# Last layer of a graph network: the x half of the final product moved into the scatter loop, and three partial sums turned straight into one PSUM bank

## The edit

- In the loop, `last_merge` uses bank 4 alone and waits until R(t - 1) has been copied, so that bank 5 is free for x.
- Each of the 49 iterations takes one block of x: VectorE copies it to T_block, TensorE turns it into bank 5 (slot of the first batch), ScalarE copies it to XT_block (after R of the first batch), TensorE multiplies it with W_upper (slot of the third batch), VectorE adds the product to the block of X in place (end of the iteration). VectorE waits ahead of the loop until x has been stored for the window loads.
- In the tail, the loads for groups 0 and 1 are issued table by table, as soon as that table's scatters have landed. TensorE turns all three sums of a block into the same place in PSUM, accumulating, which makes the reduction; a buffer SG is free when they are turned. ScalarE copies one bank pair. TensorE makes the one product with W_lower, with two bank pairs in turn. VectorE multiplies it with the inverse degree and adds X in one instruction per block. TensorE's order: turn group g + 1, then the product of g. Its loop over the groups is written out.

```diff
-            for j in range(TABLES):
-                sp.wait_ge(scattered[j], 16 * len(range(j, STEPS * BATCH, TABLES)))
-            def load_sums(g):
-                if g >= 2:
-                    sp.wait_ge(sums_used, g - 1)
...
+            for t in sorted(range(TABLES), key=lambda t: (STEPS * BATCH - 1 - t) // TABLES * TABLES + t):
+                sp.wait_ge(scattered[t], 16 * len(range(t, STEPS * BATCH, TABLES)))
+                for g in range(2):
+                    load_sums(g, t)
+            for g in range(2, GROUPS):
+                sp.wait_ge(turned[4], BLOCKS + g - 1)
                 for t in range(TABLES):
...
+                    load_sums(g, t)
...
+            def block_turned(n):
+
+                act.wait_ge(turned[4], n + 1)
+                nc.scalar.copy(XT_block, bank(5)[:, 0:P]).then_inc(acc_set[4], 1)
...
                     if s == 0:
                         if not start:
-                            evacuate_r(i - 1, 1, 1, t - 1, 1, 5)
+                            evacuate_r(i - 1, 1, 1, t - 1, 1, 4)
                     else:
-                        evacuate_r(i, (s - 1) % 2, (s - 1) // 2, t - 1, (s - 1) % 2, 4 + (s - 1) % 2)
+                        evacuate_r(i, (s - 1) % 2, (s - 1) // 2, t - 1, (s - 1) % 2, 4)
+                    if s == 1:
+                        block_turned(i - MIXED // 4)
...
             def evacuate_last(g):
-                act.wait_ge(turned[4], g + 1)
-                act.wait_ge(product[4], g)
-                nc.scalar.copy(XT_end, bank(2, 2)[:, 0:SPAN])
-                nc.scalar.copy(HT_end, bank(4, 2)[:, 0:SPAN]).then_inc(acc_set[4], 1)
+                act.wait_ge(turned[4], BLOCKS + g + 1)
+                if g >= 2:
+                    act.wait_ge(product[4], BLOCKS + g - 1)
+                nc.scalar.copy(HT_end[g % 2], bank(2 + 2 * (g % 2), 2)[:, 0:SPAN]).then_inc(acc_set[4], 1)
...
+            def take_block(n):
+
+                dve.sem_inc(gate["dve"], 1)
+                nc.vector.tensor_copy(T_block, x_block(n)).then_inc(tx_ready, 1)
+
+            def block_product(n):
+
+                dve.wait_ge(product[4], n + 1)
+                dve.sem_inc(gate["dve"], 1)
+                nc.vector.tensor_tensor(x_block(n), x_block(n), bank(5)[:, P:2 * P], ALU.add).then_inc(product_read[4], 1)
+
+            dve.wait_ge(t_stored[3], 16 * UNITS)
             with dve.Fori(MIXED // 4, ITERATIONS) as i:
+                take_block(i - MIXED // 4)
                 for s in range(4):
                     last_spread(i, s, i * 4 + s, s % 2)
-
-            def mean_rows(g):
...
+                block_product(i - MIXED // 4)
+            dve.wait_ge(product_read[4], BLOCKS)
...
-                nc.vector.tensor_tensor(rows[:], D, x_group(g), ALU.add).then_inc(product_read[4], 1)
-                dve.wait_ge(product_read[4], g + 1)
+                for j in range(GROUP):
+                    n = g * GROUP + j
+                    last = nc.vector.scalar_tensor_tensor(rows[:, j, :], bank(6 * (g % 2), 2)[:, j * P:(j + 1) * P],
+                                                          per_degree[:, n:n + 1], X[:, n, :], ALU.mult, ALU.add)
+                last.then_inc(product_read[4], 1)
...
                 if not (type(t) is int and t < 2):
-                    pe.wait_ge(r_ready, t if type(t) is int and t < MIXED else t - 1)
+                    pe.wait_ge(r_ready, t)
...
+            def turn_block(n):
+
+                pe.wait_ge(tx_ready, n + 1)
+                if not (type(n) is int and n == 0):
+                    pe.wait_ge(product_read[4], n)
+                nc.tensor.transpose(bank(5)[:, 0:P], T_block, ident[:]).then_inc(turned[4], 1)
+
+            def block_product(n):
+
+                pe.wait_ge(acc_set[4], n + 1)
+                mm(bank(5)[:, P:2 * P], XT_block, WL[:, 0, :], start=True, stop=True).then_inc(product[4], 1)
...
                     if not (start and s == 0):
-                        last_merge(t - 1, (s + 1) % 2, 4 + (s + 1) % 2)
+                        last_merge(t - 1, (s + 1) % 2, 4)
+                    if s == 0:
+                        turn_block(i - MIXED // 4)
+                    if s == 2:
+                        block_product(i - MIXED // 4)
...
+            def turn_sums(g):
+                pe.wait_ge(sums_in[g % 2], (g // 2 + 1) * (16 * TABLES))
+                if g >= 2:
+                    pe.wait_ge(acc_set[4], BLOCKS + g - 1)
                 for j in range(GROUP):
-                    nc.tensor.transpose(bank(2, 2)[:, j * P:(j + 1) * P], T_end[:, j, :], ident[:])
-                    last = nc.tensor.transpose(bank(4, 2)[:, j * P:(j + 1) * P], TX[:, j, :], ident[:])
+                    for t in range(TABLES):
+                        last = mm(bank(2 + 2 * (g % 2), 2)[:, j * P:(j + 1) * P], SG[g % 2][:, t, j * P:(j + 1) * P],
+                                  ident[:], start=(t == 0), stop=(t == TABLES - 1), is_transpose=True)
                 last.then_inc(turned[4], 1)
...
+            def last_product(g):
+                pe.wait_ge(acc_set[4], BLOCKS + g + 1)
+                if g >= 2:
+                    pe.wait_ge(product_read[4], BLOCKS + g - 1)
                 for j in range(GROUP):
...
+                    last = mm(bank(6 * (g % 2), 2)[:, j * P:(j + 1) * P], HT_end[g % 2][:, j * P:(j + 1) * P], WL[:, 1, :],
+                              start=True, stop=True)
                 last.then_inc(product[4], 1)
+
+            pe.wait_ge(product_read[4], BLOCKS)
+            turn_sums(0)
+            for g in range(GROUPS):
+                if g + 1 < GROUPS:
+                    turn_sums(g + 1)
+                last_product(g)
```

More of the change, by code:

```diff
@@ L171, in gnn_program @@
         Y = [in_space((8 + n) * UNIT * P, UNIT, P) for n in range(2)]
-        T_end, TX, A_end, B_end = (acc[:, (1 + n) * SPAN:(2 + n) * SPAN].rearrange("p (a b) -> p a b", b=P)
-                                   for n in range(4))
-        XT_end, HT_end = (acc[:, (5 + n) * SPAN:(6 + n) * SPAN] for n in range(2))
+        A_end, B_end = (acc[:, (1 + n) * SPAN:(2 + n) * SPAN].rearrange("p (a b) -> p a b", b=P) for n in range(2))
+        HT_end = [acc[:, (3 + n) * SPAN:(4 + n) * SPAN] for n in range(2)]
+        T_block, XT_block = (acc[:, 5 * SPAN + n * P:5 * SPAN + (n + 1) * P] for n in range(2))
         repeats = dst_low[:, 0:CHUNKS]
@@ L528, in _, with load_sums @@
                     load_last(i, b)
-            for j in range(TABLES):
-                sp.wait_ge(scattered[j], 16 * len(range(j, STEPS * BATCH, TABLES)))
-            def load_sums(g):
-                if g >= 2:
-                    sp.wait_ge(sums_used, g - 1)
-                for t in range(TABLES):
[L537 to L542, removed]
+            def load_sums(g, t):
+                rows = sums_d[t][0:NODES, :].rearrange("(b p) d -> p b d", p=P)
+                sp.dma_start(SG[g % 2][:, t, :].rearrange("p (a b) -> p a b", b=P),
+                             rows[:, g * GROUP:(g + 1) * GROUP, :]).then_inc(sums_in[g % 2], 16)
+            for t in sorted(range(TABLES), key=lambda t: (STEPS * BATCH - 1 - t) // TABLES * TABLES + t):
[4 more added lines that the diff above has]
+                sp.wait_ge(turned[4], BLOCKS + g - 1)
+                for t in range(TABLES):
+                    load_sums(g, t)
             for b in range(2):
@@ L881, in _ @@
                 last_iteration(i, False)
-            evacuate_r(ITERATIONS - 1, 1, 1, STEPS - 1, 1, 5)
+            evacuate_r(ITERATIONS - 1, 1, 1, STEPS - 1, 1, 4)
             def evacuate_last(g):
-                act.wait_ge(turned[4], g + 1)
-                act.wait_ge(product[4], g)
-                nc.scalar.copy(XT_end, bank(2, 2)[:, 0:SPAN])
-                nc.scalar.copy(HT_end, bank(4, 2)[:, 0:SPAN]).then_inc(acc_set[4], 1)
+                act.wait_ge(turned[4], BLOCKS + g + 1)
+                if g >= 2:
+                    act.wait_ge(product[4], BLOCKS + g - 1)
+                nc.scalar.copy(HT_end[g % 2], bank(2 + 2 * (g % 2), 2)[:, 0:SPAN]).then_inc(acc_set[4], 1)
             def finish(g):
@@ L1165, in statistics @@
                 nc.vector.tensor_scalar(var[z][:], mv[z][:, :, 1], EPS, None, ALU.add).then_inc(var_ready[s], 1)
-            D = blocks_of(bank(0, 2))
             dve.wait_ge(cleared, 2)
@@ L1380, in last_spread @@
                                         ).then_inc(l_eq, 1)
+            def take_block(n):
[6 more added lines that the diff above has]
+            dve.wait_ge(t_stored[3], 16 * UNITS)
             with dve.Fori(MIXED // 4, ITERATIONS) as i:
+                take_block(i - MIXED // 4)
                 for s in range(4):
                     last_spread(i, s, i * 4 + s, s % 2)
-            def mean_rows(g):
[L1388 to L1397, removed]
+                block_product(i - MIXED // 4)
+            dve.wait_ge(product_read[4], BLOCKS)
             def result(g):
-                dve.wait_ge(product[4], g + 1)
```

(36 more changed lines are left out.)

2 lines of the change are left out of this document (removed).

## The program it belongs to

```python
msgs = edge_val[:, None] * x[edge_dst]
h1 = segment_sum(msgs, edge_src, num_segments=n)
degree = segment_sum(edge_val, edge_src, num_segments=n)
h1 = h1 / (degree[:, None] + 1e-06)
h = concatenate([x, h1], axis=1)
out = h @ W
x = layernorm(x + out)
```

## Where the time went without the edit

| | us |
|---|---|
| median of three timed runs | 6098.09 (6089.16 to 6102.29) |
| profiled execution | 6088.35 |
| its span, first to last instruction | 6086.2 |
| POOL busy in the span | 4466.4 (73%) |
| TensorE busy | 3896.8 (64%) |
| VectorE busy | 2951.8 (48%) |
| ScalarE busy | 1055.9 (17%) |
| mean granted TensorE clock | 0.668 of full |

### One profiled run, no edit

One profiled execution on the slowest core, in us unless ns is written; L12 is line 12 of the kernel. 1 busy time (PEld: TensorE's weight loads), 2 busy tenths in 40 slices (PEclk: granted clock), 3 DMA queues, 4 the chain that ended last, 5 costly groups with the idle time before them and its releaser, 6 DMA issues.

```text
span 6086.2 us, 84731 instructions
## 1 busy us (share of the span) xinstructions
PE 3896.8 (64%) x19812; PEld 3163.1 (52%) x19814; DVE 2951.8 (48%) x6773; ACT 1055.9 (17%) x3224; POOL 4466.4 (73%) x4182
## 2 busy tenths in 40 slices
PE   3344334656566555555557999999876666666664
PEld 3333334556556543333346777777654444444443
DVE  6555556555555555555565555555551111111114
ACT  2222223100000010000002111111452222222222
POOL 7777776677777767777774777777258888888884
PEclk6666666666665665555558999999975555555556
DMA  5111112111111221111124555555245555555554
GB/s 160 53 53 53 53 52 61 52 52 52 52 52 52 58 59 53 53 53 53 53 63 129 156 157 160 159 157 157 58 72 70 73 71 70 70 71 72 70 70 103
DMA packets 553910, 484.96 MB, mean 80 GB/s; under 512 B 101177, under 2 KB 480441, under 8 KB 553858
## 3 DMA queue, kind: packets, MB, share of 16 engines
q0 software_dynamic: 226304, 272.90, 22.4%
q1 hardware_dynamic: 321170, 208.24, 11.6%
q10 hardware_dynamic: 6384, 3.21, 0.2%
HBM read 399.56 MB, written 84.39 MB: 80 GB/s over the span
## 4 chain that ended last, share of the span: by engine, by line
DMA 31%; POOL 29%; issue 17%; PE 15%; DVE 4%; ACT 3%; ACTq 1%; DVEq 0%; POOLq 0%; another core or an unknown queue 0%; SPq 0%
POOL space L563 25%; DMA sums<-R,RX 16%; DMA space<-table,IX 8%; PE ps L1482 8%; POOL sums L602 4%; DMA space<-in_x,IX 4%; DMA space<-table_p,IX 3%; ACT space L650 2%; PE ps L1619 1%; PE ps L1628 1%; DVE acc L1029 1%; PE ps L1609 1%; PE ps L1514 1%; PE ps L1660 1%; PE ps L1672 1%
## 5 line engine op out<-in xcount | busy, mean ns | idle before, releaser
L563 POOL DMA_INDIRECT space<-table,IX x1664 | 1583.5, 952 | 577.5 <-issue 514.7
L1482 PE MATMUL ps<-space 128*128 128x128 f32 x4992 | 1139.9, 421 | 1098.0 <-ACT space L650 556.9
L1482 PEld LDWEIGHTS ps<-space 128*128 128x128 f32 x4992 | 1066.2, 324 | 1166.5 <-issue 871.5
L602 POOL DMA_INDIRECT sums<-R,RX x832 | 1294.1, 1555 | 399.6 <-issue 211.6
L1029 DVE TENSOR_TENSOR acc<-acc,ps 128x128 f32 x2496 | 717.0, 287 | 896.7 <-PE ps L1482 638.1
L563 POOL DMA_INDIRECT space<-table_p,IX x832 | 787.3, 946 | 306.8 <-issue 258.1
L563 POOL DMA_INDIRECT space<-in_x,IX x832 | 789.1, 948 | 258.5 <-issue 253.0
L1746 PE MATMUL ps<-Mw,ET 128*128 128x128 f32 x1664 | 420.2, 432 | 477.4 <-ACT Mw L855 470.7
L1378 DVE TENSOR_TENSOR ET<-ps,srcF 128x512 f32<-128x512 f32 x196 | 135.6, 692 | 1112.9 <-PE ps L1746 1107.1
L1746 PEld LDWEIGHTS ps<-Mw,ET 128*128 128x128 f32 x1664 | 361.5, 320 | 535.2 <-ACT Mw L855 397.4
L628 ACT COPY IX<-srcI 128x8 int32 (+1 forms) x418 | 81.3, 195 | 2716.8 <-DMA space<-table,IX 1976.8
(11 more groups left out here) (215 smaller groups left out, 5164.8 us busy)
## 6 DMA issues: line engine op xcount, KB each, us to landing
space<-in_edge_attr_t SPq DMA_DIRECT2D x104, 512.0 KB
space<-table_q SPq DMA_DIRECT2D x832, 64.0 KB
space<-table_x SPq DMA_DIRECT2D x832, 64.0 KB, 2.0
space<-table,IX POOLq DMA_INDIRECT x1664, 2.5
space<-in_x,IX POOLq DMA_INDIRECT x832, 2.5
space<-table_p,IX POOLq DMA_INDIRECT x832
sums<-R,RX POOLq DMA_INDIRECT x832, 3.3
sums<-zeros SPq DMA_DIRECT2D x30, 320.0 KB
```

Of the source, the lines that this page charges most:

```text
L563: pool.indirect_dma_start(G[b][:, j, :], None, table, bass.IndirectOffsetOnAxis(ap=IX[b][:, j:j + 1].bitcast(u32), axis=0),).then_inc(gath ...
L602: pool.indirect_dma_start(sums_d[table], bass.IndirectOffsetOnAxis(ap=RX[q % 2][:, j:j + 1].bitcast(u32), axis=0), R[q % 2][:, j, :], None ...
L1482: last = mm(bank(2 * b, 2)[:, j * P:(j + 1) * P], rows[:, j, :], O[b][:, j, :], start=True, stop=True)
```

## Measured

New time over old: 0.9978, so close to no change.

| | before | after |
|---|---|---|
| median of 13 timed runs each, us | 6092.61 (6087.52 to 6102.29) | 6079.21 (6076.45 to 6081.88) |
| ratio, 95% interval | | 0.9978 (0.9970 to 0.9985) |
| profiled execution's span, us | 6086.2 | 6078.8 |
| start of the last scatter, us | 5996.2 | 6004.2 |
| from there to the end of the span ("tail" below), us | 90.0 | 74.6 |

The kernel is 13.4 us faster. The two profiled spans differ by 7.4 only, because in this execution the stages that the change leaves alone came out later: the first scatter of the last layer starts at 4398.5 before and at 4402.8 after, and the last batch that POOL had to wait for at 4540.8 and 4548.3. From that batch to the last scatter it is 1455.4 and 1455.9 us. A second profile of the kernel before had a tail of 87.4, so the tail gives 13 to 15 us, which is the gain within what one execution differs from the next.

What follows compares the result with a forecast made beforehand. POOL's scatters bound the loop, 7.43 us a batch, and VectorE the tail, 8.55 us a group. The tail ends 25.9 us earlier, less 1.5 for clock and 0.5 for entry: 24 us, forecast 6073, range 6062 to 6091.

Steps and rivals of the forecast that it cites:

- The loop is POOL's and covers the x work: Last layer's scatter loop: POOL's 7.43 us a batch hides the x work, under 0.7 us per iteration on any engine.
- One merge bank costs nothing: Loop: merge(t+1) waits until ScalarE has copied R(t) out; 4.7 us are spare, cost 0.
- The entry, +0.5 us: Loop's entry: first block's transpose stands ahead of merge(12), where POOL waits for ScalarE; +0.2 to +0.6 us, taken +0.5.
- The early loads bring nearly nothing: Tail's start: loads issued before the last scatter lands gain nearly nothing; group 0 complete at 6006.2, bounds 6004.5 and 6008.
- The turns of groups 0 and 1: Tail: TensorE's transposes from 6006.2 to 6010.7 and to 6013.2, half clock first, releasing the loads of groups 2 and 3.
- From there to the end: Rest of the tail: loads and stores at 6.2 us a group, then last products, statistics, normalising and store; end 6060.3.
- DMA at 6.2 us a group is late next: Tail with TensorE at full clock: a group's loads take 4.7 us and its store 1.55, so DMA sets the pace.
- What would show it: Signs: 700 scatters in 1300 us; tail 59 to 63 us from landing; DMA busy 6012 to 6040; clock 1.0 from second group.
- Rival A: Tail stays at 1.2 GHz, TensorE binds with 7.5 us a group: 13.0 us earlier, 6085; chance 0.12.
- Rival B: Loop: VectorE's copies hold POOL up, at most 0.49 us 49 times; gain 0 to 19, taken 12, 6086; chance 0.07.
- Rivals C and D: C: single merge bank and hand-overs slow loop, 6123, chance 0.05. D: stores delay loads or loop keeps gain, 6095, 0.06.

Runs made afterwards that it cites:

- with the rings open: Changed kernel with ScalarE's copy of group g + 2 ahead of normalising g, and four output buffers instead of two: tail 67.5 us, time 6070.5 us, ratio 0.9963.

## Review

### Why the prediction was right, and where it was not

The time, 6079, lies in the range and on the side that was forecast, but the gain is 13.4 us where the forecast said 24. That the time is only 6 us off is partly luck: the forecast took its 24 us from a start of 6097, where thirteen runs of the kernel before gave 6092.6. Point by point:

- *The loop is POOL's and covers the x work*: right, within the 1 to 2 us said above. 1455.9 us against 1455.4, and the run without the x work has the same. The cover was larger than stated.
- *One merge bank costs nothing*: right; the merge at 5408.67 is done at 5410.71, and R is copied again at 5415.3, 4.6 us later.
- *The entry, +0.5 us*: +0.2 in POOL's wait for the loop's first batch; what the stretch ahead of it costs is open.
- *The early loads bring nearly nothing*: right. Group 0 complete 10.2 us after the last scatter's start, before and after (10.0 forecast). That they hold up the last scatter by 2.4 us was one of the bounds.
- *The turns of groups 0 and 1* were forecast to end 17.0 us after that start (6013.2 - 5996.2) and ended at 16.9. Seven scale-and-adds were forecast at 1.9 us and took 1.91.
- *From there to the end*: **this step failed**. I priced each engine's work per group, took the largest, 6.2 us, and let no engine wait for another beyond that. ScalarE was entered as "0.9 + 2.8 us" without its order, and the store as bandwidth without its buffer. The copy behind the normalising and the two output buffers close two rings, and the results come 7.25 us apart. The forecast's tail is 90.0 - 24 = 66 us; measured 74.6; with the rings open 67.5. So 7.1 of the 8.6 us that the tail is longer are theirs, the clock behind their pauses included, for which the forecast had taken off 1.5 us. The profiled tails are 15.4 us apart and the medians 13.4; of the 2 us between, it is not shown whether they are scatter (a second profile of before has a tail of 87.4) or the stretch and the loop ahead of the tail.
- *DMA at 6.2 us a group is late next*: wrong in size. With three buffers the groups follow each other in 4.6 us, and the windows of that tail from 6020 to 6038 move 284 to 325 GB/s. A store need not be paid in its own group's time; it can run at the end, where the queue has room. What stood in the way, once the rings were open, was the pause that two buffers force on the loads. The queue is late next after that, in one of the two profiles.
- *What would show it*: 700 scatters in 1300 us came true. Not so the tail, 69.0 us from the last scatter's landing to the end where 59 to 63 were named, nor the clock at full from the second group on, nor a queue busy from 6012 to 6040: it moved nothing from 6016 to 6019.
- *Rival A*, the tail at 1.2 GHz, gives by accident the measured size (13 us), but is not what happened: the granted clock was 0.79 in the mean from 6014.5 to 6072.8. The kernel after turned groups 0 and 1 with 42 transposes and nothing else on TensorE, and the clock rose in them:

```profile
6018.00:6020.00 2.00, 2.00 (x19) 2.00 (x18) 0.00 (x0) 0.91 (x1) 0.00 (x0) 0.95 0.03 8
```

It had been 0.50 up to 6018, in the same run of transposes (columns as in the earlier trace rows). The Trainium skill (TensorE: Matmul & The Clock Gate, Part 4: PE-mode transpose) has transposes not counted in the way products are; on this chip and for fp32 tiles the measurement decides, and they lift the clock.
- *Rival B*, POOL held up by VectorE's copies: not one scatter in the loop took over 1.57 us. It is the copy that pays: 0.49 us in the median, 0.22 at the least, 0.59 at the most, against my "no more than 0.29". Its length depends on where in a scatter it begins:

```profile
4550.17 1.55 POOL L601 DMA_INDIRECT sums<-R,RX  x1 [0.30 <-issue]
4550.31 0.22 DVE L1388 COPY acc<-X 128x128 f32 x1
...
4935.38 1.55 POOL L601 DMA_INDIRECT sums<-R,RX  x1 [0.30 <-DMA sums<-R,RX]
4936.22 0.25 DVE L1388 COPY acc<-X 128x128 f32 x1
...
5411.29 1.55 POOL L601 DMA_INDIRECT sums<-R,RX  x1 [0.31 <-issue]
5411.84 0.53 DVE L1388 COPY acc<-X 128x128 f32 x1
```

The 47 copies that began 0.50 to 0.84 us into a scatter all ended 1.1 us after its start, however long that made them; the two that began 0.14 and 1.01 us in took 0.22. The Trainium skill (SBUF — State Buffer, SBUF: two separate sides) says the first to take the shared port pair holds it for its whole instruction and the other blocks. The trace agrees that one waits, here VectorE, but the copies ended while the scatter's instruction of 1.55 us was still running.
- *Rivals C and D* did not come. D had the stores delay the loads; what a store delayed here was VectorE's result two groups later.

### What to carry to other kernels

When VectorE's work is cut in a pipeline of five engines, don't take the largest sum of busy time as the new pace: write each engine's order for two groups, with every buffer's release, and follow the ring from a group's result back to the instruction that needs it. An engine's order (copy g + 2 behind normalise g) and a small number of buffers can each close a ring, and with one opened the other goes on setting the pace: both edits brought 7 us of tail where one brought 1.3 and the other 2.8. After that look at whether the loads pause: here a third buffer took as much again out of the tail, 8 us.

### What the runs showed of the hardware beyond what I expected

- Extra products can be nearly free: 39 more per iteration of 29.7 us, 16.8 us of work at 1.2 GHz, made the loop of some 1456 us 1 to 2 us longer. The clock rose to 2.4 GHz in the burst, and what followed ran at it too.
- The clock fell four times in the new tail before TensorE's last product, each time around a pause of TensorE. The first, in a window (columns as in the earlier trace rows) and in the timeline: 0.75 in the mean of 6024 to 6026, with a pause of 3.0 us up to 6025.65.

```profile
6024.00:6026.00 2.00, 0.35 (x2) 0.35 (x3) 1.97 (x10) 0.00 (x0) 0.00 (x0) 0.75 1.19 295
6025.65 3.84 PE L1820 MATMUL ps<-ident,space 128*128 128x128 f32 x21 [3.00 <-DMA space<-sums]
```

- Hardware loads of 448 KB that are queued beside POOL's indirect DMA stretch its landing from 3.2 to between 5.3 and 6.0 us, in each run that had them; with the loads issued after the landing it was 3.28 us. A VectorE copy beside the same instruction ends 1.1 us after that instruction's start, as shown under Rival B.
